# A mixture-of-experts tail: second last tile transposed by TensorE, first tile's loads issued by two queues

## The diff under test

The two last tiles, instead of the last one alone, are turned by TensorE; `turn_hidden` of tile NT-2 stands ahead of `down` of tile NT-3, and the store and load of tile NT-2 fall away. For tile 0, SyncE issues two of the four row loads, and both queues read the row's address before they wait for the scatter.

```diff
@@ SyncE
             sp.wait_ge(etab_ready, 1)
+            row = sp.value_load(row_i[0:1, 0:1], min_val=0, max_val=E * REGION - P)
             sp.wait_ge(zeroed, 16 * E)
             sp.wait_ge(scattered, 16 * TOPK * NTILE)
+            for q in range(2, 4):
+                sp.dma_start(xs[32 * q:32 * q + 32, 0, :, :],
+                             expert_in[ds(row, P), C // 4 * q:C // 4 * (q + 1)].rearrange("(i r) k -> r i k", i=4)
+                             ).then_inc(xs_loaded[0], 16)
             sp.wait_ge(gate_ready, 1)
...
-            for n in range(NT - 4, NT - 1):
+            for n in range(NT - 4, NT - 2):
                 hidden_in(tile(n - 1))
                 hidden_out(tile(n))
-            hidden_in(tile(NT - 2))
+            hidden_in(tile(NT - 3))
@@ ScalarE
-            def load_tile(j):
-                row = act.value_load(row_i[0:1, ds(j.n, 1)], min_val=0, max_val=E * REGION - P)
-                for q in range(4):
+            def row_of(j):
+                return act.value_load(row_i[0:1, ds(j.n, 1)], min_val=0, max_val=E * REGION - P)
+
+            def load_tile(j, row=None, groups=4):
+                if row is None:
+                    row = row_of(j)
+                for q in range(groups):
...
             def transposed_hidden(j):
-                act.wait_ge(ht_ready, 1)
+                act.wait_ge(ht_ready, j.n - (NT - 2) + 1)
...
             act.wait_ge(etab_ready, 1)
+            first = row_of(tile(0))
             act.wait_ge(zeroed, 16 * E)
             act.wait_ge(scattered, 16 * TOPK * NTILE)
-            for n in range(3):
+            load_tile(tile(0), first, 2)
+            for n in range(1, 3):
...
-            for n in range(NT - 4, NT):
+            for n in range(NT - 4, NT - 1):
                 turn(tile(n), tile(n - 1), tile(n - 2), tile(n + 3) if n + 3 < NT else None)
+            silu(tile(NT - 1))
+            transposed_hidden(tile(NT - 2))
+            result(tile(NT - 3))
             transposed_hidden(tile(NT - 1))
             result(tile(NT - 2))
             result(tile(NT - 1))
@@ VectorE
-            def step(j, coming):
-                if coming is None:
+            def step(j, coming, by_pe=False):
+                if by_pe:
+                    if coming is not None:
+                        rows_turned(coming)
+                    gated(j, True)
                     pairs_of(j)
-                    gated(j, True)
                 else:
...
-                step(tile(n), tile(n + 1) if n < NT - 1 else None)
+                step(tile(n), tile(n + 1) if n < NT - 1 else None, n >= NT - 2)
@@ TensorE
             def turn_hidden(j):
                 pe.wait_ge(hid_ready, j.n + 1)
+                pe.wait_ge(hidT_ready, j.n)
...
-                ffn(tile(n), known[n], tile(n - 2), known[n - 2])
+                if n < NT - 1:
+                    ffn(tile(n), known[n], tile(n - 2), known[n - 2])
+                else:
+                    ffn(tile(n), known[n], None, None)
+            turn_hidden(tile(NT - 2))
+            down(tile(NT - 3), known[NT - 3])
             turn_hidden(tile(NT - 1))
             down(tile(NT - 2), known[NT - 2])
             down(tile(NT - 1), known[NT - 1])
```

## The program it belongs to

```python
scores = jnp.einsum('bsd,ed->bse', x, Wg)                  # 8 experts
topk_scores, topk_idx = jax.lax.top_k(scores, 2)
h1 = jnp.einsum('bsd,efd->bsef', x, W1)                    # 256 -> 512
h2 = jnp.einsum('bsd,efd->bsef', x, W2)
hidden = jax.nn.silu(h1) * h2
expert_out = jnp.einsum('bsef,edf->bsed', hidden, W3)      # 512 -> 256
...
return jnp.einsum('bse,bsed->bsd', gating, expert_out)     # added to the residual
```

## Where the time went without the edit

| what | value |
|---|---|
| device time, median of three | 749.35 us |
| the profiled execution: its own time, its span | 748.77 us, 747.0 us |
| TensorE busy, share of the span | 548.0 us, 73% |
| the same, within 600 to 650 us | 50.00 us of 50, granted clock 1.00 |
| the same, within 718 to 732 us | 7.69 us of 14, granted clock 0.76 |
| last token scatter lands | 503.35 us (chain of waits: 501.33 + 2.02) |
| first upward product starts | 508.70 us |
| copy from `acc` to the output starts | 736.27 us |

### Profiler output for the unedited kernel

The page is one execution under the profiler, slowest core; times in us unless marked ns, Lnnn a source line. Parts: engine busy times, 40 slices in busy tenths (PEclk is TensorE's granted clock), DMA queues, the critical chain, the costliest instruction groups (busy, mean ns, idle before and its releaser), DMA issues.

```text
span 747.0 us, 17161 instructions
## 1 busy us (share of the span) xinstructions
PE 548.0 (73%) x6048; PEld 385.9 (52%) x6049; DVE 460.0 (62%) x1168; ACT 300.2 (40%) x657; POOL 206.8 (28%) x218
## 2 busy tenths in 40 slices
PE   2787888986799420357687868706999999999971
PEld 1565656654498310246566756602655565565540
DVE  1588989997781999994276977852434343443410
ACT  1126488886563320565384523201222323223220
POOL 2331222220003000000260003761444454544541
PEclk9798999998967575675579989858999999999985
DMA  4210112111138886203303096883666766766635
GB/s 123 57 57 16 44 43 72 50 28 44 48 84 207 222 198 169 87 4 60 76 4 117 5 353 238 313 177 79 141 143 148 154 154 145 164 147 153 153 71 127
DMA packets 111474, 87.31 MB, mean 117 GB/s; under 512 B 40704, under 2 KB 99760, under 8 KB 110896
## 3 DMA queue, kind: packets, MB, share of 16 engines
q1 hardware_dynamic: 72880, 70.54, 32.3%
q0 software_dynamic: 8640, 9.51, 7.6%
q10 hardware_dynamic: 29888, 6.35, 4.8%
HBM read 47.74 MB, written 36.14 MB: 112 GB/s over the span
## 4 chain that ended last, share of the span: by engine, by line
PE 46%; DVE 21%; ACT 8%; DMA 7%; issue 6%; POOL 4%; ACTq 3%; SPq 2%; POOLq 0%; DVEq 0%
PE ps L2073 15%; PE ps L2089 8%; PE ps L1759 4%; DVE arena L1258 4%; DVE arena L1340 4%; POOL expert_in L795 3%; PE ps L1960 2%; ACT arena L503 2%; PE ps L1728 2%; DVE arena L1210 2%; DMA hid_rows<-arena 2%; PE ps L1737 2%; PE ps L1777 2%; ACTq L968 2%; PE ps L1897 2%
## 5 line engine op out<-in xcount | busy, mean ns | idle before, releaser
L2073 PE MATMUL ps<-arena 128*128 x320 | 145.4, 598 | 21.2 <-DVE arena L1667 21.1
L2073 PEld LDWEIGHTS ps<-arena 128*128 128x128 f32 x320 | 61.1, 192 | 82.9 <-issue 81.1
L1677 DVE TENSOR_TENSOR arena<-arena,ps 128x512 f32<-128x512 f32 x40 | 27.5, 687 | 111.8 <-PE ps L2073 93.7
L2089 PE MATMUL ps<-arena 128*128 x320 | 79.1, 392 | 8.2 <-ACT arena L1132 6.3
L816 POOL DMA_INDIRECT acc<-arena,acc_id x40 | 63.3, 1583 | 77.0 <-DMA gate_row<-gates,gate_id 44.4
L1121 ACT COPY arena<-arena 128x512 f32<-128x512 f32 x39 | 24.1, 618 | 145.9 <-DMA arena<-hid_rows 138.4
L2089 PEld LDWEIGHTS ps<-arena 128*128 128x128 f32 x320 | 61.9, 195 | 35.6 <-issue 28.2
L1258 DVE SCALAR_TENSOR_TENSOR arena<-arena,taps 128x257 f32<-128x257 f32 x144 | 64.0, 513 | 8.3 <-ACT arena L867 8.3
L1759 PE MATMUL ps<-arena 128*128 128x257 f32 x192 | 55.4, 435 | 11.7 <-ACT arena L856 5.5
L1897 PE MATMUL ps<-arena 64*32 64x128 f32 (+1 forms) x1088 | 20.3, 283 | 48.1 <-DMA arena<-arena 44.3
L805 POOL DMA_INDIRECT gate_row<-gates,gate_id x40 | 39.1, 978 | 52.4 <-DVE gate_id L1661 42.3
(11 more groups left out here) (219 smaller groups left out, 1067.9 us busy)
## 6 DMA issues: line engine op xcount, KB each, us to landing
arena<-in_W SPq DMA_DIRECT2D x24, 512.0 KB, 10.0
hid_rows<-arena SPq DMA_DIRECT2D x39, 256.0 KB, 2.9
arena<-hid_rows SPq DMA_DIRECT2D x156, 64.0 KB
arena<-expert_in ACTq DMA_DIRECT2D x160, 32.0 KB
gram<-arena SPq DMA_DIRECT2D x16, 144.0 KB, 3.8
arena<-gram SPq DMA_DIRECT2D x4, 576.0 KB, 10.0
arena<-arena SPq DMA_DIRECT2D x16, 144.0 KB
v_rows<-h SPq DMA_DIRECT2D x16, 136.0 KB, 10.2
```

The lines of the kernel that those rows point to most:

```text
L1677: V.tensor_tensor(o, a, b, ALU.mult).then_inc(hid_ready, 1)
L2073: last = mm(ps[:, bank + j.slot, :], xsT[:, j.slot, c * P:(c + 1) * P], w[:, ds(e, 1), c, :].rearrange("p o f -> p (o f)"), start=(c == 0) ...
L2089: last = mm(ps[:, 6, 0:C], hidT[:, j.slot, f * P:(f + 1) * P], w3[:, ds(e, 1), f, :].rearrange("p o c -> p (o c)"), start=(f == 0), stop=( ...
```

## A guess before measuring

The prediction took TensorE to bound the expert stage between its ends, and GpSimd's scatter chain the changed tail. 749.35 less 3.4 us (tail) and 1.5 us (front) gave 744.45, told as 744.5 us, range 742.5 to 747.3.

## Timing with the edit

Faster: a run takes 0.67% less time than it did.

| | before | after |
|---|---|---|
| device time, median (15 runs each, side by side) | 748.38 us | 743.93 us |
| ratio after to before, 95% interval | | 0.9933 (0.9907 to 0.9958) |
| the profiled execution: own time, span | 748.77, 747.0 us | 741.56, 739.8 us |
| last token scatter starts | 501.33 us | 500.43 us |
| first upward product starts | 508.70 us | 506.32 us |

The single times spread widely: 745.29 to 752.73 us before, 740.3 to 749.2 after. So the start times are compared by their distances. The two spans differ by 7.2 us: 0.90 of it lies ahead of the last token scatter, where nothing was changed, 1.48 between it and the first upward product (7.37 to 5.89), 0.07 in the middle (207.81 to 207.74), 4.34 from the last upward product to the copy (19.76 to 15.42), and 0.41 in the copy and what follows.

What follows compares the result with a forecast made beforehand.

Steps and rivals of the forecast that it cites:

- the chain of scatters: Tail, GpSimd: after the change each scatter waits for the one before to land; last scatter at 729.1 instead of 732.47.
- I take 4.2, since one spacing is 5.35: Tail: spacing assumed for the last three scatters, raised from the free spacing of about 4.0 us.
- the scatters keep the 5.35 us spacing: Rival for the tail: three spacings of 5.35 us put the last scatter at 732.5, so the tail gains nothing.
- the sum: Whole kernel: 749.35 less 3.4 us for the tail and 1.5 us for the front, 744.45 us.
- strongest case against the change: Whole kernel: tail gains nothing, front gains 1.5 us, colliding early round trips cost 3.8 us; 751.7 us, no own chance given.
- the two issues that leave ScalarE's queue: Front, tile 0 loads: two of ScalarE's four issues, 0.47 us each, leave its queue; 0.9 us saved.
- the early address read: Front: reading the address before the wait saves about 0.6 of 1.04 us between last token scatter's landing and first issue.
- hold back the first silu: Front: ScalarE's queue also delays the first silu, so all that follows moves by 1.5 us.
- the earlier start: Front to middle: TensorE, busy 50.00 of 50 us in the middle, carries the 1.5 us front gain through to the end.
- the collisions of early round trips: Early expert stage: the changed start makes two hidden-row round trips collide, 1.9 us each, costing 3.8 us.

## Afterwards

### Why the prediction was right, but for one step

**The outcome.** Forecast were 744.5 us and 4.85 us less than the 749.35 us then known; measured were 743.93 us and a ratio of 0.9933, which is 5.0 us, with an interval of 3.1 to 7.0. That 4.85 and 5.0 lie so close is luck. The main cause, by the traces, is the tail. The store and load of the second last tile's hidden rows through DRAM stood between TensorE's last upward product and its last two downward ones; without them the last scatter came 11.71 us behind the last upward product instead of 15.96. With the tail part alone it took 12.06 and 11.79 us, and the times of that kernel were 0.9982 (0.9948 to 1.0016) and 0.9937 (0.9905 to 0.9968) of the kernel before. The rest is the front, 1.5 us.

**What binds the tail afterwards: right.** The prediction said that the chain of scatters would bind, each waiting for the one before to land, at about 4.2 us each. The spacings after are 3.99, 4.14 and 3.96 us. With the last scatter freed of that wait it came 1.87 us behind its forerunner, and the copy to the output started 1.70 us earlier. With the downward product of the third last tile put ahead of the transposes its result was ready 0.43 us earlier and its scatter still waited for the landing. For the first of the three spacings it is a near tie, though: with the change that result was ready at 716.89, and its scatter began 0.78 us behind it, as in the kernel before, where the result was what released it (722.32 to 723.10). When the tail part alone was run a second time, the scatter was again 0.78 us behind its result, 0.60 behind the landing, and that spacing was 4.38 us. The landing alone sets only the two later ones. By the Trainium skill, DMA: Bandwidth & Descriptors, section "Anatomy of one DMA — SWDGE (gpsimd) path", most of a transfer's fixed cost is the wait for the write's receipt and not its setup. The trace agrees in that most of a spacing lies behind the instruction: the second last scatter's ended at 723.38, and the next began only at 725.77. How much of these 2.39 us is the receipt, no run here shows.

**The reading of the old tail: wrong in one step.** "I take 4.2, since one spacing is 5.35", and the rival "the scatters keep the 5.35 us spacing", took that spacing for a landing. It was TensorE: the two products behind its wait for the round trip took 3.21 and 3.67 us instead of 1.99, and the last result was ready only at 730.78. The second last scatter had moved its data by then; the DMA engines' share (the last but one figure) in the kernel before was

```profile
729.00:730.00 1.00, 0.00 (x0) 0.50 0.80 67
730.00:730.50 0.50, 0.00 (x0) 0.98 0.85 129
730.50:731.00 0.50, 0.00 (x0) 1.00 0.00 0
```

with the last scatter at 732.47. The granted clock, by stretches of the kernel before (us, TensorE busy, clock, DMA share, GB/s), tells why:

```profile
718.80:722.50 3.70, 0.03 (x1) 1.00 0.41 72
722.50:727.00 4.50, 3.59 (x9) 0.58 0.25 29
727.00:731.00 4.00, 3.27 (x8) 0.62 0.31 33
```

TensorE stood still for 3.7 us at full clock, and the products behind the pause ran mostly at the lower of its two levels, 1.2 instead of 2.4 GHz. With idle matrix work put into that pause, and nothing else changed, the granted clock stayed at 1.00, both products took 1.99 us and the spacing fell from 5.35 to 4.13 us. The Trainium skill, TensorE: Matmul & The Clock Gate, section "What's actually happening", says that the clock is halved after TensorE has been idle. The trace agrees: 1.00 in the pause, 0.58 and 0.62 behind it. So of the 4.25 us that the tail saved from the last upward product to the last scatter, 2.98 is the earlier scatter of tile NT-3 (from 6.59 to 3.61 us behind that product), 1.39 the last spacing (5.35 to 3.96), which the products at the lower clock had made long, and -0.12 the spacing between. (0.91 us of the old last spacing stays unexplained: the last scatter began 1.69 us behind its result, that of tile NT-3 0.78.) The misreading cost the sum 0.5 us: for its sake the prediction raised the spacing from the 4.0 us that it had read to 4.2, three times over, 12.6 us, and the three came to 12.09. From the scatter of tile NT-4 it so gave 3.4 us, where 16.00 fell to 12.09, 3.91 us. Its strongest case against the change, a tail that gains nothing, rested on the same misreading.

**The front: right in size, with two small errors that cancel.** The prediction gave 0.9 us to the two issues that leave ScalarE's queue and 0.6 to the early address read, 1.5 in all. From the last token scatter to ScalarE's first issue it was 3.06 us and is 2.24, so the address read gave 0.82; from there to the end of its last issue for tile 0 2.39 and 1.46, so the issues gave 0.93; but the loads then landed 0.27 us later behind it (1.33 to 1.60). The sum is 1.48. The prediction also had ScalarE's queue, with the loads of the first tiles in it, hold back the first silu; counted from the last token scatter, that silu came 2.03 us earlier (13.07 to 11.04), so the queue took nothing back of the 1.5. The Trainium skill, DMA: Bandwidth & Descriptors, section "Issuing engines are not separate DMA queues", says that DMAs from different engines run on the same 16 DMA engines, and its rules say that spreading the issue only saves the issuing engine's time. The traces agree, as 0.93 us of issue were saved and the landing became no quicker.

**Carried through the middle: right.** The prediction let the earlier start pass through the middle whole. From the first upward product to the last it was 207.81 us before, 207.74 after, 207.33 with the front alone. TensorE does pause there, early on, for 3.7 us in all before and 3.4 after, so the collisions of early round trips that the prediction feared did not show. But two executions with the tail part alone took 210.17 and 206.56 us there; that before and after agree to 0.07 us is in part luck.

**What the times do not settle.** How the gain divides between front and tail is read from the traces; by the times the two look alike, 3.1 us for the front alone and 3.0 for the tail alone. The front alone measured 0.9958 (0.9925 to 0.9992), which holds the 0.998 that 1.5 us would be, and the tail alone 0.9982 and 0.9937, with intervals that overlap that of the front. The old tail also varies by its round trip: in the kernel before it was 15.96 us from the last upward product to the last scatter, with the front alone 14.29, with the same tail code. Four executions with the new tail, one of them with the product ahead of the transposes, took 11.71, 12.06, 11.79 and 12.17. So by these traces the tail is worth 2.1 to 4.3 us, depending on how late the round trip lands; the 4.25 us of the profiled pair is the upper end, and the 7.2 us between the two profiled spans are more than the change is worth.

### What to carry to other kernels

At the end of a pipeline a round trip through DRAM that was hidden behind other tiles comes to light, and TensorE can do the turning there since it has nothing else to do. Price such a pause twice: its own length, and the work behind it, which can run at the lower clock (here 3.21 and 3.67 us instead of 1.99). When a chain of operations of differing spacing is read, look at each spacing for what released it: only those released by the operation ahead tell what that operation costs. Where two releases lie within a few tenths of a microsecond of each other, as at the third last scatter here, the profile names only the later.

### What was not expected of the hardware

- Behind the pause of 3.7 us the two products took 3.21 and 3.67 us; with the pause filled by idle matrix work they took 1.99 us each.
- With the front part alone, and the old tail, that pause was 2.05 us; the granted clock was still 1.00 while TensorE stood still and for 0.6 us of the product behind the pause, was 0.51 from 722.5 to 723.0 us, and the two products took 3.18 and 3.67 us. In the kernel after a pause of 2.12 us in the middle, at 548.63 us, left the clock at 1.00 and the product behind it at 1.99 us.
- Before, and with the front alone, the last scatter started 1.69 and 1.70 us behind the end of its result and the chain of waits puts 1.42 us of it down to "issue" in both; the scatter of tile NT-3 started 0.78 and 0.77 us behind its own. What fills the difference was not tried.
- One kernel, that with the tail part alone, spent 210.17 and 206.56 us in the stretch from the first to the last upward product in two executions. TensorE waited 5.1 us of the first and 1.3 of the second; in the first the chain of waits runs over two early round trips through DRAM whose stores took 5.01 and 3.58 us to land.
